# Running each tile's front two steps ahead of its attention, in place of three

### What does this kernel compute?

```python
x = x + global_latent_attn(rmsnorm(x, norm1_w), ...)      # layer 0, causal, 16 heads, 4 key heads
x = x + local_gqa_attn(rmsnorm(x, norm2_w), ...)          # layer 1, window of 64
...
def sdpa(q, k, v, mask):
    scores = jnp.einsum('bhqd,bhkd->bhqk', q, k) / np.sqrt(HD).astype(np.float32)
    scores = jnp.where(mask, scores, jnp.float32(-1e+30))
    probs = jax.nn.softmax(scores, axis=-1)
    return jnp.einsum('bhqk,bhkd->bhqd', probs, v)
# then layernorm, cross attention, layernorm, experts (top 2 of 8), layernorm
```

### Which lines change?

A tile's front runs two steps ahead of its attention, not three. By the formulas that use the constant, the prelude goes from 12 moments to 9 and holds the fronts of tiles 0 and 1 (before: 0, 1 and 2); step s runs the front of tile s + 2 (before: s + 3), so fronts stand in steps 0 to 13 (before: 0 to 12). Waits that count tiles ahead follow. The operations and their numbers stay.

```diff
 WHOLE, PART = 0, 1
-AHEAD, AFTER, LOCAL = 3, 1, 3
+AHEAD, AFTER, LOCAL = 2, 1, 3
 EIGHTHS, STAGES, APART = 8, 10, 3
 PRELUDE = APART * (AHEAD - 1) + STAGES // 2 + 1
 LAST_STEP = NT - 1 + LOCAL
```

### What did one profiled run look like?

How to read it: one execution, slowest core, us unless ns; L and a number is a source line. 1 busy time by engine, 2 the same in 40 slices (tenths; PEclk the granted TensorE clock), 3 DMA queues, 4 the chain that set the end, 5 groups by cost and what they waited for, 6 DMA issues and landing times.

```text
span 1008.5 us, 20247 instructions
## 1 busy us (share of the span) xinstructions
PE 861.0 (85%) x7356; PEld 649.9 (64%) x7356; DVE 656.5 (65%) x1203; ACT 586.5 (58%) x853; POOL 355.0 (35%) x629
## 2 busy tenths in 40 slices
PE   4678999889899867888851599999999999999990
PEld 2233333433333436777741499999999999999990
DVE  3776655778544645777747677667676766757633
ACT  1357787466778425777631367565665756666543
POOL 2555433454422222333210504443434344343321
PEclk9899999999999988999985599999999999999995
DMA  9321231222200100000006466757666575776416
GB/s 279 64 43 37 38 44 32 44 38 51 45 17 17 32 16 2 2 22 22 22 2 234 164 213 187 238 167 234 199 209 223 177 233 178 233 204 194 146 22 177
DMA packets 87735, 113.41 MB, mean 112 GB/s; under 512 B 57963, under 2 KB 77112, under 8 KB 78840
## 3 DMA queue, kind: packets, MB, share of 16 engines
q1 hardware_dynamic: 78840, 100.52, 32.6%
q0 software_dynamic: 8832, 12.06, 6.5%
HBM read 87.53 MB, written 12.45 MB: 99 GB/s over the span
## 4 chain that ended last, share of the span: by engine, by line
PE 70%; DVE 11%; ACT 9%; issue 5%; DMA 4%; POOL 1%; SPq 1%; DVEq 0%; ACTq 0%; POOLq 0%
PE PS L1642 13%; PE PS L1644 13%; PE PS L1643 13%; PE PS L1466 6%; PE PS L1376 5%; PE PS L1443 4%; ACT PF L661 3%; PE PS L1437 2%; ACT CPT L683 2%; PE PS L1515 2%; PE PS L1538 2%; DVE CLG L1066 2%; PE PS L1550 2%; PE PS L1396 2%; PE PS L1339 2%
## 5 line engine op out<-in xcount | busy, mean ns | idle before, releaser
L661 ACT ACTIVATE PF<-PS 128x1024 f32<-128x1024 f32 x190 | 185.5, 1024 | 62.3 <-PE PS L1443 62.0
L1642 PE MATMUL PS<-XH,WH 128*128 128x256 f32 x736 | 212.5, 289 | 1.7 <-DVE XL L1264 1.4
L1644 PE MATMUL PS<-XH,WL 128*128 128x256 f32 x736 | 210.3, 286 | 0.0
L1643 PE MATMUL PS<-XL,WH 128*128 128x256 f32 x736 | 210.3, 286 | 0.0
L1260 DVE TENSOR_TENSOR WL<-RAWW,WH 128x2048 fp32r<-128x2048 f32 x69 | 157.8, 2288 | 28.3 <-ACT WH L767 28.3
L1642 PEld LDWEIGHTS PS<-XH,WH 128*128 128x128 f32 x736 | 143.1, 194 | 2.3 <-DVE XL L1264 1.8
L1643 PEld LDWEIGHTS PS<-XL,WH 128*128 128x128 f32 x736 | 143.3, 195 | 0.0
L1644 PEld LDWEIGHTS PS<-XH,WL 128*128 128x128 f32 x736 | 143.1, 194 | 0.0
L767 ACT CAST WH<-RAWW 128x2048 fp32r<-128x2048 f32 x69 | 131.4, 1904 | 16.4 <-DMA RAWW<-in_experts 16.4
L613 POOL DMA_INDIRECT YA<-EO,NOW x46 | 90.8, 1975 | 131.0 <-DMA YA<-EO,NOW 70.8
L778 ACT ACTIVATE SG<-PS 128x512 f32<-128x512 f32 x92 | 55.2, 599 | 117.6 <-PE PS L1644 116.7
(11 more groups left out here) (205 smaller groups left out, 1478.3 us busy)
## 6 DMA issues: line engine op xcount, KB each, us to landing
RAWW<-in_experts SPq DMA_DIRECT2D x69, 1024.0 KB, 5.0
XD<-X SPq DMA_DIRECT2D x4, 512.0 KB, 2.9
YA<-X SPq DMA_DIRECT2D x4, 512.0 KB, 5.3
X<-YA SPq DMA_DIRECT2D x8, 256.0 KB, 4.5
out<-X SPq DMA_DIRECT2D x8, 256.0 KB, 2.1
X<-in_x SPq DMA_DIRECT2D x1, 1024.0 KB, 7.8
hide<-in_hides SPq DMA_DIRECT2D x1, 800.0 KB, 6.4
X<-in_x SPq DMA_DIRECT2D x1, 768.0 KB, 8.2
```

The lines of the kernel that those rows point to most:

```text
L661: act.activation(PF[:, n % GSLOTS], ps_s[:, n % GBANKS].rearrange("p e n -> p (e n)"), ACT.Exp, scale=SCALE).then_inc(s_gexp, 1)
L1642: pe.matmul(into, hs, hm, start=start, stop=False, skip_group_check=True)
L1643: pe.matmul(into, hs, lm, start=False, stop=False, skip_group_check=True)
L1644: return pe.matmul(into, ls, hm, start=False, stop=stop, skip_group_check=True)
```

### How long did it take before?

| what | value |
|---|---|
| time, median of 3 runs | 1011.19 us (1010.97 to 1013.88) |
| profiled execution: time | 1010.34 us |
| profiled execution: span | 1008.5 us |
| TensorE matmul busy | 861.0 us (85%) |
| VectorE busy | 656.5 us (65%) |
| ScalarE busy | 586.5 us (58%) |
| GpSimd busy | 355.0 us (35%) |

### What did the forecast say?

It took tile 0's chain to bound the prelude, and nearly full TensorE and ScalarE step 13. -0.3 + 1.8 + 1.5 = +3.0 us, some perhaps absorbed by VectorE's backlog, gave 1013.8 us, range 1011.2 to 1017.5.

### What happened to the run time?

The edit cost 0.52% of the run time.

The changed kernel took 1016.34 us (median of 6 runs, 1014.72 to 1018.39), the kernel before 1011.37 us beside it (6 runs, 1010.31 to 1013.88). The ratio is 1.0052, with a 95% interval of 1.0037 to 1.0067: slower by 3.7 to 6.8 us. A second set of runs gave 1016.2 against 1011.05 us, ratio 1.0048 (1.0031 to 1.0066).

A forecast was written before the change was run, and what follows sets the result against it.

The forecast's parts named there:

- A shorter prelude brings some 0.3 us at the start: Prelude: with tile 2's front gone from beside tile 0's chain, step 0 may start some 0.3 us earlier.
- The way to a faster kernel that was named: Prelude: VectorE and GpSimd less crowded, step 0 5 us earlier, about 1008 us; chance of faster by over 0.3%: 0.08.
- One more step with a front, +1.8 us: Step 13: the added front lengthens a step where TensorE and ScalarE are nearly full, +1.8 us.
- Tile 1 finished behind tile 2's turn, +1.5 us: Before step 1: VectorE copies tile 2's turn first, so tile 1's query stack lands late, about +1.5 us.
- Some of the delay is taken up by VectorE's backlog in steps 1 to 3: Steps 1 to 3: VectorE's backlog may absorb some delay; forecast 1013.8 us despite a sum of +3.0 us.
- its own sum of +3.0 us: Whole kernel: -0.3 at the start, +1.8 in step 13, +1.5 for tile 1's late stack.
- Later short steps should hold: Later short steps: five moments stay between a stack's issue and its first use, so no added delay expected.
- the chances: Whole kernel's time: faster by over 0.3% 0.08, within 0.3% 0.47, slower by over 0.3% 0.45.

### Why the time rose by 5 us, and where the prediction was right and wrong

The main cause: the change takes one tile's front (the work that makes a tile's queries and keys) out of the prelude, where TensorE waits for a transposing DMA anyhow and the front cost nothing, and puts one into step 13, where it lengthens the step from 20.6 to 22.4 us. Step 13 took 22.44 us in both profiles of the change. Moving the last front alone from step 12 to step 13 of the old kernel gave the same 22.45 us. Cutting 1.15 us out of that front's projection in the changed kernel made the step 1.15 us shorter, and the median was then 2.2 us above the old kernel's in place of 5.0. Beside it stands the start: in the changed kernel tile 1 is finished late, and finishing it first brought the median from 1016.2 to 1014.07 us.

**A shorter prelude brings some 0.3 us at the start: too high, it brings 0.2 us at most.** The first scores began at 30.81, 29.75, 29.51 and 29.81 us in four profiles with three tiles in the prelude (mean 29.97), and at 29.61, 30.04, 30.52 and 29.99 us with two (mean 30.04). Counted from the start of tile 0's own projection, that is 15.7 to 15.8 us in six of them, of either kind. In the other two the next tile's projection still took 2.90 us, in place of 1.53, and there it is 16.88 us with three tiles and 16.65 with two. Tile 0's own chain, up to its query stack, sets that moment. The way to a faster kernel that was named, an earlier start by several us, fails with it.

**One more step with a front, +1.8 us: right.** It was read off two steps with the same 15 half units of attention, one with a front and one without. 1.84 us was measured. The reason given, that TensorE and ScalarE are nearly full there, holds for TensorE alone: in step 13 of the old kernel it was busy 19.58 us of 20.59, ScalarE 15.41. Issuing a projection twice there added 1.29 us of TensorE and 1.28 us of step. Step 12 gave back 2.72 us when its front was taken away, so a front costs more there; a price read from one step holds for that step.

**Tile 1 finished behind tile 2's turn, +1.5 us: right in the mechanism; its size is not separated from the clock.** In the changed kernel VectorE copies tile 2's turned rows before it finishes tile 1, and TensorE waited 2.06 us for tile 1's query stack ahead of step 1. Step 1's first scores came 10.1 us after step 0's in both profiles of the change and 8.5 us in that of the kernel before: 1.6 us later, as forecast. Further on the price is less plain. The projection that opens step 3 came 38.1 us after the first scores in all three profiles, but from 38 to 46 us the granted clock was 0.60 in the kernel before and 0.79 in the changed one; and the 1.1 us by which the change is longer to the opening of step 4 arises in step 3, where the clock fell once more in the change. From the first scores to that opening, kernels with the old prelude took 53.20 to 54.66 us (mean 54.2), those with the new one 55.44 to 55.79 us (mean 55.7), and 53.28 us with tile 1's last stages moved ahead of tile 2's turn. The surest price is that of the medians: that move was worth 2.1 us, with whatever the clock had in it.

**Some of the delay is taken up by VectorE's backlog in steps 1 to 3: the step that failed, together with the next.** The forecast was set at 1013.8 us, below its own sum of +3.0 us, for that reason. In the median nothing was saved: with 2.1 us tile 1's lateness cost more than the 1.5 us forecast, not less. Whether VectorE made up a part of it ahead of step 3, the traces leave open, as the clocks differ there. Later short steps should hold, it said; one more wait of 0.47 us for tile 2's stack appeared (0.48 us with tile 1 finished first) and none after it.

**The sum has no term for what lies behind the pipeline.** 1.84 + 2.1 = 3.9 us, and the medians moved by 5.0. By subtraction some 1.1 us remain, or 1.6 if tile 1's lateness is taken at the 1.5 us forecast. In the pair of profiles 2.9 us arise behind the pipeline, where the work is the same and TensorE's granted clock moves between its two levels. The length of that stretch, from the last projection to the router's totals, goes with its clock: 191.8 to 192.7 us in three profiles at a mean of 0.92, 194.8 to 195.6 us in five at 0.89 to 0.91. Why one execution is granted the one and another the other is not shown. The short prelude does not decide it: the changed kernel with a lighter last projection took 192.7 us there, and the old kernel with the last front late 195.6. That a later arrival makes the low clock likelier is possible: with the projection issued twice in three steps the old kernel's steps grew by 3.9 us in sum and its median by 7.0 (interval 3.8 to 8.0), and with it issued twice in step 13 alone the step grew by 1.28 us and the median by 2.1 (0.2 to 3.3). But both intervals hold the growth of the steps alone, and the profiles do not order by the time at which the pipeline ended. This part stays open. So the forecast, 2.6 us above the kernel before, fell short by some 2.4 us: 0.3 for a gain at the start that did not come, 0.6 at tile 1, 0.4 taken off for the backlog, and the 1.1 behind the pipeline. The range of 1011.2 to 1017.5 us held the time, in part because it was wide; the chances put within 0.3% a little ahead of slower, and it was slower by 0.5%.

The same kernel was granted its clock differently in two executions: from 386 to 396 us it was 0.51 in one profile of the change and 0.67 in the other. The Trainium skill's page "TensorE: Matmul & The Clock Gate", under "What's actually happening", says that the window in which the chip watches TensorE's activity runs freely and does not start anew with a kernel, so that the same kernel is granted its clock differently from run to run. The two profiles agree with it as far as they go.

### What carries over to other kernels?

Work in a pipeline's prelude is free as long as another chain sets its end; taking work out of it then gains nothing, and the work turns up in a full step at its full price, which two steps with and without it tell beforehand. When a prelude is shortened, go through each engine's list in order at the seam: here the engine that finishes tile 1 now stood behind a copy that waited for tile 0's first scores, and running three stages two moments earlier gave 2.1 us back. A sum of terms on the path can miss by some us where the clock of a lightly loaded stretch differs from execution to execution; before reading such a stretch from one pair of profiles, profile the same stretch in other kernels.

### What did the runs show of the hardware that was not expected?

The same work took up to 3.8 us more or less with the clock that TensorE was granted. From the last projection to the totals, eight profiles took 191.8 to 195.6 us, the three short ones at a mean clock of 0.92 and the five long ones at 0.89 to 0.91. Within it, from 386 to 396 us, the clock was 0.83 in the old kernel, 0.51 in the changed one and 0.98 in the old one with a projection issued twice, though none of these kernels changes the work of that stretch. The clock also fell within the pipeline, for a few us in step 3, in both profiles of the change (0.57 and 0.62 from 68 to 72 us), and stayed at 1.00 there in the kernel before.
